# Decoder layer on one core: the row order of the stacked query and key loads

## The edit

Within each stack the destination rows are ordered otherwise. Before, part m of feature d lay in row 3d + m (of the 48 rows of even or odd heads), so that each load wrote every third partition. After, it lies in row 16m + d, and each load writes 16 neighbouring partitions. Queries and keys change alike. Sources, sizes, number of loads, their order and the matmuls over the 48 rows stay as they are.

```diff
                 for t, (dst, parts) in enumerate(((qs[b % 2], (0, 0, 1)), (ks[b % 2], (0, 1, 0)))):
                     for par in range(2):
                         for m, hl in enumerate(parts):
-                            row = 64 * par + m
-                            sp.dma_start(dst[row:row + STACK:3, :, :], rows[hl, t, par, :, :, :]
+                            row = 64 * par + m * HD
+                            sp.dma_start(dst[row:row + HD, :, :], rows[hl, t, par, :, :, :]
                                          ).then_inc(stack_in[b % 2], 16)
```

## The computation

```python
def _L0_attn_ref(x, Wq, bq, Wk, bk, Wv, bv, Wo, bo):
    ...
    q = split_heads(x @ Wq + bq)      # 16 heads of 16
    k = split_heads(x @ Wk + bk)
    v = split_heads(x @ Wv + bv)
    scores = jnp.einsum('bhqd,bhkd->bhqk', q, k) / math.sqrt(hd)
    ...
    probs = jax.nn.softmax(scores, axis=-1)
    ctx = jnp.einsum('bhqk,bhkd->bhqd', probs, v)
    ...
    return ctx @ Wo + bo
...
x = _layernorm(x + _L0_attn_ref(x, ...), axis=-1)
x = _layernorm(x + _L0_xattn_ref(x, ctx_768, ...), axis=-1)
x = _layernorm(x + _L0_ffn_ref(x, ...), axis=-1)
```

## Baseline

| | |
|---|---|
| median of 3 runs | 741.41 us (740.92 to 743.18) |
| profiled execution | 743.18 us, span 741.5 us |
| TensorE (PE) busy | 600.4 us, 81% |
| VectorE (DVE) busy | 549.1 us, 74% |
| ScalarE (ACT) busy | 384.9 us, 52% |
| GpSimd (POOL) busy | 329.6 us, 44% |
| DMA moved | 104.64 MB, mean 141 GB/s |
| stack loads | 48 loads of 128 KB |

### Profiler output for the unedited kernel

How to read it: one execution, slowest core, us unless ns; L and a number is a source line. 1 busy time by engine, 2 the same in 40 slices (tenths; PEclk the granted TensorE clock), 3 DMA queues, 4 the chain that set the end, 5 groups by cost and what they waited for, 6 DMA issues and landing times. The chain is left out here.

```text
span 741.5 us, 13174 instructions
## 1 busy us (share of the span) xinstructions
PE 600.4 (81%) x5020; PEld 405.4 (55%) x5020; DVE 549.1 (74%) x995; ACT 384.9 (52%) x564; POOL 329.6 (44%) x360
## 2 busy tenths in 40 slices
PE   4795687987899889898986760689999999999950
PEld 2451243443354534444553450479988889888840
DVE  4437675636777668877756748789999999999664
ACT  3543166783356434454651311277877877876425
POOL 9531033465136325524552420555555555563225
PEclk9897588997799989999998985589999999999965
DMA  8643624458001640110011004758788777785173
GB/s 223 214 54 108 90 86 145 143 184 215 2 1 34 106 147 1 57 59 30 1 60 56 1 5 167 246 209 276 247 280 278 252 278 279 258 296 174 37 233 114
DMA packets 74381, 104.64 MB, mean 141 GB/s; under 512 B 5184, under 2 KB 62216, under 8 KB 73296
## 3 DMA queue, kind: packets, MB, share of 16 engines
q1 hardware_dynamic: 70576, 93.58, 41.0%
q0 software_dynamic: 3744, 10.23, 3.7%
HBM read 81.84 MB, written 21.89 MB: 140 GB/s over the span
## 5 line engine op out<-in xcount | busy, mean ns | idle before, releaser
L235 DVE TENSOR_REDUCE rowmax<-M 128x1 f32<-128x384 f32 (+3 forms) x176 | 104.6, 636 | 48.1 <-PE M L225 46.9
L208 PE MATMUL HB<-xT,w 128*128 128x256 f16 (+1 forms) x1104 | 109.9, 261 | 6.6 <-DVE xT L1528 6.6
L1292 POOL DMA_INDIRECT scratch_ys<-y,dst x39 | 75.7, 1940 | 86.3 <-DVE y L1543 80.6
L653 ACT ACTIVATE probs<-R 128x1024 f32<-128x1024 f32 x80 | 80.6, 1026 | 53.4 <-PE R L963 53.3
L1669 PE MATMUL YB<-w,h 128*128 128x256 f16 x936 | 105.9, 273 | 0.8 <-issue 0.8
L208 PEld LDWEIGHTS HB<-xT,w 128*128 128x128 f16 x1104 | 95.7, 99 | 18.9 <-DVE xT L1528 8.6
L1373 ACT ACTIVATE hf<-HB,b 128x256 f32<-128x256 f32 (+1 forms) x184 | 71.3, 439 | 58.0 <-PE HB L208 54.4
L1669 PEld LDWEIGHTS YB<-w,h 128*128 128x128 f16 x936 | 91.4, 98 | 11.4 <-issue 1.1
L524 POOL TENSOR_SCALAR_AFFINE_SELECT probs<-probs 128x256 f32<-128x256 f32 x128 | 49.7, 410 | 101.6 <-ACT probs L653 101.1
L220 PE MATMUL M<-ks,qs 48*128 48x128 f16 (+3 forms) x256 | 39.2, 347 | 33.2 <-DVE rowmax L235 22.8
L1555 DVE SCALAR_TENSOR_TENSOR h<-hf,h 128x512 f16<-128x512 f32 (+1 forms) x92 | 56.9, 619 | 3.2
(11 more groups left out here) (240 smaller groups left out, 1036.0 us busy)
## 6 DMA issues: line engine op xcount, KB each, us to landing
w1f<-in_W SPq DMA_DIRECT2D x23, 1024.0 KB, 5.8
w2f<-in_W SPq DMA_DIRECT2D x23, 1024.0 KB
scratch_qk<-qk SPq DMA_DIRECT2D x8, 512.0 KB, 3.9
scratch_ax<-stage SPq DMA_DIRECT2D x16, 256.0 KB, 2.7
scratch_vw<-stage SPq DMA_DIRECT2D x16, 256.0 KB, 2.8
vw<-scratch_vw SPq DMA_DIRECT2D x4, 1024.0 KB, 5.9
a_x<-scratch_ax SPq DMA_DIRECT2D x4, 1024.0 KB, 7.5
parts<-scratch_ys SPq DMA_DIRECT2D x8, 512.0 KB, 8.5
```

What stands on the lines that cost most here:

```text
L208: last = nc.tensor.matmul(out, left(a, k), right(b, k), start=(k == 0 and m == 0), stop=(k == n - 1 and m == 2))
L235: return nc.vector.tensor_reduce(rowmax[:, t, par * PAIRS + p0:par * PAIRS + p0 + pairs], bank[:, 0:pairs * wide].rearrange("p (n w) -> p ...
L653: A.activation(probs[:, n % RING, :, :], bank[:, :, :], ACT.Exp, scale=1.0 / (QS * QS)).then_inc(empty, 1)
L1292: pool.indirect_dma_start(out=dram["ys"], in_=y[:, n % 2, t, :], in_offset=None, out_offset=bass.IndirectOffsetOnAxis(dst[:, at:at + 1], 0 ...
```

## On the chip

Slower: a run takes 0.8% more time than it did.

| | before | after |
|---|---|---|
| median | 741.61 us (740.92 to 743.18, 4 runs) | 747.07 us (746.45 to 747.99, 4 runs) |
| ratio | | 1.008 [1.0053, 1.0106] |
| span of the profiled execution | 741.5 us | 744.6 us |

Medians are over all runs, while ratios and their 95% intervals leave out the few runs in a slower state, at most two of a set.

The account below looks back on a forecast made before the run. It took TensorE and the loads feeding it as the bound: 7.4 us for batches 2 and 3, perhaps 2 for batch 0, less 2 to 3 absorbed, about 7 us more, giving 748.5 us, range 740 to 756 us.

Parts of the forecast that it names:

- Main cause: Ahead of batches 2 and 3, slower-landing stack loads lengthen TensorE's already open waits, 3.7 us each, 7.4 together.
- The destination sets the rate: In the twelve stack loads of a batch, the narrow destination, not issue, sets the rate; 16 neighbouring rows are narrower still.
- The size per batch: Stack loads of a batch: 11.2 us of transfer at about 140 GB/s grows by a third, 3.7 us per batch.
- Batch 0: Ahead of batch 0's score maxima little slack was expected, so slower loads add perhaps 2 us.
- Later work absorbs 2 to 3 us: In later work, 2 to 3 us of the added time is absorbed, since other engines' waits overlap.
- The sum: Whole kernel: 7.4 us for batches 2 and 3, perhaps 2 for batch 0, 2 to 3 absorbed, leaving about 7 us.
- The port rule: Stack loads: four neighbouring partitions share a DMA port, so 16 neighbours use four ports and every third row eight; no size.

## Looking back

### Why the prediction was right, and where its steps missed

**Main cause, right.** The prediction said that narrower destinations would drain more slowly and that the open waits ahead of batches 2 and 3 would grow by as much. The kernel went from 741.61 to 747.07 us, and the main cause is TensorE's wait for the last stack loads of batches 2 and 3: 2.93 and 4.69 us before, 5.69 and 5.97 us after, together 4.0 us more. With neighbouring rows in batches 2 and 3 alone the waits were 5.92 and 4.93 us and the kernel lost 0.5% [0.16%, 0.84%]. With neighbouring rows in batches 0 and 1 alone it lost nothing (0.9981 [0.9954, 1.0008]). A second set of runs of the whole change gave 748.93 against 743.76 us, a ratio of 1.009 [1.0053, 1.0127], with waits of 5.80 and 5.62 us. The waits are not the whole account, as the paragraph on the sum says.

**The destination sets the rate, right.** This was inferred from 115 to 170 GB/s for the 16-row loads beside 388 GB/s for broad ones. Other spacings of the rows, with the same reads, moved the median landing time: 6.5 us with neighbouring rows (6.1 in a second trace), 4.7 with every third, 3.0 with every second and 3.1 with every fourth. The times of the kernels follow in the same order: 747.07 us for neighbouring rows beside 741.61 for every third, and 732.28 and 732.57 for every second and every fourth beside 742.86 for every third on their chip.

**The size per batch, too large.** The prediction took a third more transfer time, 3.7 us per batch. The waits grew by 2.8 us in batch 2 and 1.3 in batch 3. In the DMA view of batch 3 the twelve loads take about 12.2 us where they took 10.5, a sixth more. The prediction also kept the issue time of 7.65 us for twelve loads. In fact a load of neighbouring rows is issued in 0.43 us instead of 0.60, so the last one was queued about 2.1 us sooner (5.55 us for twelve). Whether the sooner queueing made up for part of the slower drain wasn't isolated. Batch 3 grew less than batch 2 in every trace with neighbouring rows there: from the first issue to the first maxima batch 2 took 2.8, 2.9 and 3.0 us more than before and batch 3 took 1.4, 1.0 and 0.3. Why stays open.

**Batch 0, wrong.** The prediction gave it 2 us, as only part of its interval looked like slack. No trace has a wait for the loads there, and the run with neighbouring rows in batches 0 and 1 cost nothing. The 5 us between the last issue and the maxima, plus the 0.21 us of idle time, did not tell when the last load landed. The DMA rate of that stretch is below 75 GB/s from 43.1 us on before and from 44.8 us on after, and the maxima begin at 45.82 and 47.40 us.

**Later work absorbs 2 to 3 us, about right in size, for another reason.** Between the first maxima of batch 2 and the issue of batch 3's stack 71.68 us became 69.93, so 1.75 us came back; the two other traces with neighbouring rows in batch 2 have 69.14 and 70.15. From batch 3's maxima to the first expert transposes nothing did (181.3 us in both traces). The prediction gave overlapping waits of other engines as the reason. What the traces show is TensorE's clock: its mean over the 20 us from batch 2's first maxima on was 0.59 before and 0.73 to 0.75 in those three. That is a coincidence in the same stretch, not an isolated cause.

**The sum, in part luck.** The prediction had 7.4 us for the waits, 2 for batch 0 and 2 to 3 absorbed, about 7. Measured were 4.0, nothing and 1.75, which leaves about 2.3 us; from batch 2's stack to the experts the two traces of the whole change are 2.5 us longer than the one before. The kernel lost 5.5 us and, in the second set, 5.2 (intervals of 3.9 to 7.9 and 3.9 to 9.4 us). So about half of the loss has a measured place behind the longer waits. The rest may lie ahead of batch 2's stack, where the two traces are 2.8 and 1.9 us late; about 1 us of that is an early projection that ran at a higher clock in the one trace of before. Kernels with every second and every fourth row, which are faster than before, have 1.3 and 1.5 us there too. The cause of this part stays open, and the closeness of 7 to 5.5 does not confirm the terms.

**The port rule.** The Trainium skill, page "SBUF — State Buffer", section "Door 1: The DMA port swizzle" (the prediction gave the page's title in a longer form), says that bits 2 to 4 of the partition number pick one of eight clusters and bit 6 one of its two ports, so that rows 32 apart share a port. By it the 16 rows of a load put at most 4, 3, 2 and 2 rows on one port for distances of 1, 3, 2 and 4. The measured order agrees, and a rule by distance alone does not, since 2 beats 3. The same section gives about 436 GB/s for all 16 ports, so 27 GB/s for one. An estimate from it is 1.2 and 0.9 us for a load of 128 KB with four and three rows of 8 KB on its fullest port; twelve loads would need 14.4 and 10.8 us. The DMA views have about 12.2 and 10.5 us of transfer for batch 3 (36 and 31 slices of 0.34 us), so every third row is near that estimate and neighbouring rows did better than loads strictly one after the other would. That exactly four neighbours share a port was not isolated by a run.

### What to carry to other kernels

When a load into few partitions gates an engine, try other spacings of its destination rows. Here the kernels with every second or fourth row took 1.4 to 1.5% less than the one with every third, and neighbouring rows 0.8% more, for the same bytes. Those two spacings put two rows of a load on each group of four neighbours (groups 32 apart counted as one), which is the even spread by the port rule above. Look first whether the load's landing has a wait behind it: the same change in batches 0 and 1 cost nothing. A wait behind which TensorE's clock falls can be worth more than its length: here 5.5 us of waits less went with 10.6 us less time. Making it longer cost no more of the clock here, and part of the added wait came back.

### What the runs showed that I had not expected

- A load of 16 neighbouring partitions is issued by SyncE in 0.43 us, one of every second, third or fourth partition in 0.60 us. Fast issue and late landing go together here, so issue time says nothing of the transfer.
- The layout before was itself 10 to 11 us from the best spacing tried: every second row took 732.28 us beside 742.86. Of that 5.5 us are shorter waits. The rest arises behind them, mostly where TensorE's clock stayed at its full level and had been at 0.50 for 14 us after batch 2's wait.
- One early projection took 5.28 us in six traces and 4.21 in one, with a granted clock of 0.81 and 0.91 in its stretch, and that moved the start of everything behind it by a microsecond. A single trace that stands 2 to 3 us later at 165 us into the kernel does not by itself tell what the change costs.
